# A mixture-of-experts kernel: at least four tiles for expert 0, and an earlier release of the first output buffer

### Which function is being tuned?

```python
logits = einsum(rms_norm(xn) * router_scale / sqrt(F), router_logits)      # xn = layernorm(x)
_, choices = approx_max_k(logits, k=2)
weights = softmax(logits), renormalised over the two choices
sorted_xs = xn[token of each (token, choice), sorted by expert]
gate_out = ragged_dot(sorted_xs, w_gate, group_sizes=tokens_per_expert)    # 512 -> 2 x 512
activation = gelu(gate_out[:, 0]) * gate_out[:, 1]
expert_outputs = ragged_dot(activation, linear, ...) * per_expert_scale    # 512 -> 512
out = x + sum over the two choices of weight * expert_output
```

### Which lines change?

`HEAD` gets a third number, so that the fourth column (tile 3) is known without the table; expert 0's count is raised to at least 512 after group 3; GpSimd issues the gather of tile 3 ahead of its wait for the table and frees `y` for tile 0's output before that too. GpSimd takes half of the one-hots of group 3 (it had a quarter), some steps on ScalarE and VectorE around tiles 0 and 1 swap places, and the queue of weight loads brings the next expert's gate and up weights ahead of the down weights.

```diff
-HEAD = (2, 3)
+HEAD = (2, 3, 4)
...
-    VECTOR_HOTS = [[(0, range(SOME))]] * 2 + [[(0, range(SOME)), (1, range(SOME // 2))]] * 2
-    POOL_HOTS = [[(1, range(SOME))]] * 2 + [[(1, range(SOME // 2, SOME))]] * 2
+    FIRST_CHOICE, SECOND_CHOICE = [(0, range(SOME))], [(1, range(SOME))]
+    VECTOR_HOTS = [FIRST_CHOICE, FIRST_CHOICE, FIRST_CHOICE + [(1, range(SOME // 2))], FIRST_CHOICE]
+    POOL_HOTS = [SECOND_CHOICE, SECOND_CHOICE, [(1, range(SOME // 2, SOME))], SECOND_CHOICE]
...  sync
             with sp.Fori(2, E - 1) as e:
+                load_gate_up(e + 1)
                 load_down(e)
-                load_gate_up(e + 1)
...  gpsimd
         def gather(s, known=NT):
-            at = s if isinstance(s, int) and s < HEAD[1] else column(s)
+            at = s if isinstance(s, int) and s < HEAD[2] else column(s)
...
         def scatter(s):
-            at_least(pool, added, 16 * s)
-            pool.sem_inc(y_free, 1)
+            if not (isinstance(s, int) and s == 0):
+                at_least(pool, added, 16 * s)
+                pool.sem_inc(y_free, 1)
             pool.wait_ge(y_done, s + 2)
...
         hots(3)
         for stored in x_out:
             pool.wait_ge(stored, 16)
+        pool.sem_inc(y_free, 1)
         pool.wait_ge(xn_out[3], 16)
         pool.wait_ge(weight_out[2], 16)
         pool.wait_ge(slot_done, 3)
+        following(3)
         pool.wait_ge(table_done, 1)
         before_last = pool.value_load(table[0:1, LAST_AT:LAST_AT + 1], min_val=2 * E - 2, max_val=NSLOT - 4)
-        following(3)
         scatter(0)
...  scalar, rest
+            tokens_out(2)
             exponent(EARLY, 1)
-            tokens_out(2)
             logits_out(2)
             tokens_out(3)
-            exponent(MID, 2)
+            logits_out(3)
             act.sem_inc(y_done, 1)
             inputs_high(0)
-            logits_out(3)
+            exponent(MID, 2)
             square_gate(0)
...  vector, rest
             hots(2, slice(0, 1))
+            inputs_low(0)
             below_top(MID, 2)
-            inputs_low(0)
             capture(0)
...
             locate(3)
+            at_least_so_many(3, HEAD[2] * P)
             inputs_low(1)
+            gelu(0)
             capture(1)
-            rows_of_slots(2, slice(*HEAD))
-            gelu(0)
+            rows_of_slots(2, slice(*HEAD[0:2]))
             activate(0, 0)
```

### Where does the old version spend its time?

The page is one execution under the profiler, slowest core; times in us unless marked ns, Lnnn a source line. Parts: engine busy times, 40 slices in busy tenths (PEclk is TensorE's granted clock), DMA queues, the critical chain, the costliest instruction groups (busy, mean ns, idle before and its releaser), DMA issues.

```text
span 1094.8 us, 24779 instructions
## 1 busy us (share of the span) xinstructions
PE 1033.0 (94%) x9672; PEld 838.8 (77%) x9673; DVE 646.1 (59%) x1227; ACT 311.3 (28%) x523; POOL 151.4 (14%) x198
## 2 busy tenths in 40 slices
PE   5879999899999999999999999978899999999995
PEld 5768888788888888888888878746778787778784
DVE  4668887764554545454553657787664565564652
ACT  4233334221111212121121122221353454253432
POOL 0000010000000000000000002242333333333332
PEclk9989999999999999999999999989899999999999
DMA  7000030001100100001100422142553554653332
GB/s 263 13 3 10 5 101 2 3 1 59 39 1 3 55 18 26 1 2 59 39 1 1 144 81 83 72 137 88 135 173 59 163 126 96 171 166 64 89 61 44
DMA packets 45157, 72.74 MB, mean 66 GB/s; under 512 B 6433, under 2 KB 14753, under 8 KB 45089
## 3 DMA queue, kind: packets, MB, share of 16 engines
q1 hardware_dynamic: 28576, 43.53, 11.7%
q0 software_dynamic: 7920, 18.76, 9.2%
q10 hardware_dynamic: 8592, 9.44, 2.7%
HBM read 53.56 MB, written 18.16 MB: 66 GB/s over the span
## 4 chain that ended last, share of the span: by engine, by line
PE 76%; DVE 12%; issue 4%; DMA 4%; ACT 3%; POOL 0%; DVEq 0%; ACTq 0%; POOLq 0%; SPq 0%
PE proj L768 13%; PE proj L769 13%; PE proj L770 13%; PE core L1561 6%; PE core L1563 6%; PE core L1562 6%; DMA moe_xg<-xn_dram,moe_place_in 3%; PE proj L161 3%; PE proj L162 2%; PE proj L163 2%; PE core L237 2%; PE core L824 2%; PE core L254 1%; PE turn L811 1%; PE turn L1548 1%
## 5 line engine op out<-in xcount | busy, mean ns | idle before, releaser
L1561 PE MATMUL core<-moe_ew_hi,moe_xgt_hi 128*128 128x512 f32 x280 | 115.7, 413 | 3.2 <-DVE moe_half_gelu L1893 2.2
L1563 PE MATMUL core<-moe_ew_hi,moe_xgt_lo 128*128 128x512 f32 x280 | 111.4, 398 | 0.0
L1562 PE MATMUL core<-moe_ew_lo,moe_xgt_hi 128*128 128x512 f32 x280 | 111.3, 397 | 0.0
L768 PE MATMUL proj<-xt_hi,sa_wq_hi 128*128 128x512 f32 x256 | 102.2, 399 | 0.0
L769 PE MATMUL proj<-xt_lo,sa_wq_hi 128*128 128x512 f32 x256 | 100.0, 391 | 0.0
L770 PE MATMUL proj<-xt_hi,sa_wq_lo 128*128 128x512 f32 x256 | 99.8, 390 | 0.0
L768 PE MATMUL proj<-sa_wo_hi,sa_ot_hi 128*128 128x512 f32 x240 | 97.1, 405 | 0.0
L769 PE MATMUL proj<-sa_wo_lo,sa_ot_hi 128*128 128x512 f32 x240 | 93.6, 390 | 0.0
L770 PE MATMUL proj<-sa_wo_hi,sa_ot_lo 128*128 128x512 f32 x240 | 93.6, 390 | 0.0
L1006 DVE TENSOR_TENSOR sa_qt<-proj,consts 128x512 f32<-128x512 f32 x64 | 44.1, 689 | 77.0 <-PE proj L770 77.0
L1014 DVE TENSOR_TENSOR x<-proj,x 128x512 f32<-128x512 f32 x64 | 43.7, 682 | 68.7 <-PE proj L770 68.6
(11 more groups left out here) (266 smaller groups left out, 2183.9 us busy)
## 6 DMA issues: line engine op xcount, KB each, us to landing
moe_gu_raw<-experts_dram SPq DMA_DIRECT2D x34, 512.0 KB, 7.0
moe_dn_raw<-experts_dram SPq DMA_DIRECT2D x14, 512.0 KB, 5.7
out_dram<-x SPq DMA_DIRECT2D x4, 1024.0 KB, 4.5
x<-x_dram SPq DMA_DIRECT2D x1, 3072.0 KB, 14.3
raw<-aq_dram ACTq DMA_DIRECT2D x3, 1024.0 KB, 5.1
raw<-ao_dram ACTq DMA_DIRECT2D x3, 1024.0 KB, 5.4
xn_dram<-x SPq DMA_DIRECT2D x3, 1024.0 KB, 6.5
raw<-xq_dram ACTq DMA_DIRECT2D x4, 256.0 KB, 6.1
```

The source lines that it names most:

```text
L768: pe.matmul(out, lhs_hi, rhs_hi, start=first, stop=False)
L1561: pe.matmul(to, lhs_hi[:, c, :], piece_hi, start=(c == 0), stop=False)
L1562: pe.matmul(to, lhs_hi[:, c, :], piece_lo, start=False, stop=False)
L1563: mm = pe.matmul(to, lhs_lo[:, c, :], piece_hi, start=False, stop=(c == KC - 1))
```

### What were the times without the change?

| | |
|---|---|
| time, median of 3 runs (lowest to highest) | 1099.79 us (1097.62 to 1100.02) |
| the profiled execution: time / span | 1096.54 us / 1094.8 us |
| TensorE (PE) busy | 1033.0 us, 94% |
| VectorE (DVE) / ScalarE (ACT) / GpSimd (POOL) busy | 59% / 28% / 14% |
| share of PE in the chain that ended last | 76% |
| granted TensorE clock, 757 to 769 us | 0.87 of full |
| PE busy, 757 to 769 us | 6.78 of 12 us |
| PE busy, 781 to 793 us | 11.89 of 12 us |

### What was expected?

TensorE was taken to bound the kernel, starving where the change acts. The terms 0.5 + 5.0 + 1.8 - 1.5 were summed to about 5.5 us less, forecasting 1094.3 us, range 1090.8 to 1097.6 us.

### What happened to the run time?

Change in run time: -1.0%.

| | before | after |
|---|---|---|
| time, median (lowest to highest) | 1099.57 us (1097.62 to 1100.02, 4 runs) | 1088.24 us (1087.24 to 1089.04, 4 runs) |
| profiled execution: time / span | 1096.54 / 1094.8 us | 1087.81 / 1086.0 us |
| TensorE busy | 1033.0 us | 1033.1 us |
| share of TensorE in the chain that ended last | 76% | 88% |
| TensorE's waits for a gather | 11.8 us in 6 | none |

The kernel is 11.3 us faster; the ratio is 0.990, 95% interval 0.988 to 0.992. TensorE does the same work; idle time is what went.

What follows compares the result with a forecast made beforehand.

Steps and rivals of the forecast that it cites:

- the terms of the sum, 0.5 + 5.0 + 1.8 - 1.5: Early gain left, tile 3's gather wait, slower products after it, minus expert 1's weight rounding; given as about 5.5 us less.
- the order of the weight loads: In the queue of weight loads: the changed order was priced at nothing.
- Removing TensorE's wait for the rows of tile 3: At tile 3's gather: issued at about 758, it lands before TensorE asks, removing 4.96 us and most of 1.8 us.
- The early release of the buffer `y`: At the copy of 764.78, which waited for `y` and holds up tile 2's down product: called needed, no separate size.
- GpSimd's doubled share of the one-hots: Group 3, before the last inversion: 3.2 us become about 6.3; nearly all the early 2 us lost, 0.5 us stays.
- products at the lower clock: After the idle stretch at tile 3: nine products 0.43 us apart instead of 0.23; most of 1.8 us saved.
- The swaps at the start: Tiles 0 and 1: gelu(0) 0.8 us earlier, of tile 1's gate product's 2.21 us wait; tile 0 about 1.5 us earlier.
- The rounding of expert 1's weights on VectorE: At tile 3: this 4.63 us of work meets the tile with less slack and gives back about 1.5 us.
- The bound of four tiles for expert 0: Expert 0's tile count: it has five tiles already, so the bound adds no tile.

### Why was the prediction wrong?

**The direction was right, the size was half of what came.** 5.5 us less were forecast, to 1094.3 us (the terms of the sum, 0.5 + 5.0 + 1.8 - 1.5, add up to 5.8); 11.3 us less were measured, 1088.24 us. The main cause of the outcome is a step that was priced at nothing: the order of the weight loads in the queue. With that order alone put into the kernel before, the time fell from 1097.88 to 1089.61 us; with it alone taken out of the kernel after, the time was 1094.95 us and TensorE's five waits for late gathers (7.3 us) were back.

**The step that failed: "the order of the weight loads I price at nothing".** No reason was given for it, and all rows that the prediction names are from before 800 us, where the diff has most of its lines. The list of TensorE's waits over the whole kernel before has 11.8 us for gathers in 6 waits, the 5.0 us at tile 3 being only one; the other five stand at the expert changes, one for each run of the loop that the diff reorders. What the order changes is not what is loaded, nor when it is needed, but when it is asked for: with the down weights first, a wait that ends late held back four loads that could have gone, and six loads of 512 KB went out within 5 us ahead of a gather. The gather took 6.65 us instead of 3.5 with the DMA engines full (share 1.06 over 7 us, against 0.53 after the change), and TensorE asks for the rows 5.2 us after the gather is issued. A kernel with the new order but all six loads held to one burst took 1096.03 us and had the five waits again (6.6 us), which shows the burst as the cause. The waits sum to 6.8 us before, the stretch gave 8.0. Of the other 1.2 us, 1.1 are in TensorE's busy time, 276.5 us in that stretch before and 275.4 with the new order, with as many records and a granted clock of 1.00 in both; what lengthened it is open.

**Removing TensorE's wait for the rows of tile 3: right, as a mechanism.** The 4.96 us of idle time are gone, the gather goes out 3.8 us ahead of the table, and with everything but the load order the kernel is 3.3 us faster by its ratio (1.9 to 4.7). The forecast for this part was 5.5 us, so it was mis-sized too. In the stretch where this part acts, from the inversion of group 0 to the 5th rounding of activations, TensorE took 112.3 us before, 109.8 after, 108.3 with the load order put back and 107.1 with the one-hots shared as before. The early release of the buffer `y`, called needed too, was not tried alone.

**GpSimd's doubled share of the one-hots: the sign was right, the price too low.** From 3.2 us they were forecast to take 6.3 and to end about when TensorE needs them for the last inversion, the product that gives the slots of group 3; 1.5 of the 2 us gained ahead of it were to be lost. They took 7.7 us (748.45 to 756.15), because one of them took 2.41 us instead of 0.6 beside VectorE's subtraction of 751.00 to 753.36. TensorE idled 3.22 us ahead of the inversion (with the one-hots shared as before it did not idle there, and came to the inversion 3.4 us earlier), and the granted clock from 757 to 760 us was 0.50, the lower of its two levels, where it had been 1.00 before the change. The prediction counted 1.8 us for products at the lower clock as saved; they were only moved there. From the 1st to the 5th rounding of activations after gave 0.8 us in all.

**The swaps at the start: one part right, one wrong, and one gain not forecast.** Tile 0 was to start about 1.5 us earlier: in the three kernels of the experiments that have these swaps it did, 46.8 us after the inversion of group 0 instead of 48.4. In the profiled execution after it did not (48.3), because its router products just ahead ran at a granted clock of 0.50 and took 5.30 us instead of 3.60; what lowered the clock in that execution is open. The wait ahead of tile 1's gate product was to shrink by 0.8 us of its 2.21; it was 2.43 us after. Not forecast was that TensorE reached tile 0's gate product with the granted clock at 1.00, where it had been 0.50, and took 3.0 us for it (734.61 to 737.6) instead of 5.5 (732.89 to 738.4). Up to the first rounding of activations after is 1.7 us shorter, and 3.2 us with the load order put back, where 2 us were forecast ahead of the loss at the inversion. Which of the swaps does it was not tried.

**The rounding of expert 1's weights on VectorE (4.63 us), which was to give back 1.5 us: right that it bites, but less than forecast.** TensorE's wait behind it was 0.8 us before and 1.4 after; in the kernel after with the one-hots shared as before, where tile 3 came earlier, it was 3.63 us.

**The bound of four tiles for expert 0 adds no tile: right.** Expert 0 had five tiles, and the scatters from `y` are 34 in both profiles.

### What carries over to other kernels?

Two loads swapped in a queue look free when both arrive long before they are needed. Ask instead what each entry waits for and what it holds back: a queue in order turns a late wait at its head into a burst behind it, and the burst can make a small transfer late that has little slack, here a gather with 1.7 us of it. And before a term is priced at nothing, ask the profile of the whole kernel for the waits that the touched line could end, not only in the stretch with the most changed lines.

When an idle stretch is removed, list what the same engine waits for next; here the inversion (3.22 us) and, with that gone, the rounding of expert 1's weights (3.63 us) stood ready to take most of it.

### What did the runs show of the hardware that was not expected?

A gather of 128 rows by GpSimd landed after 3.5 us in the median. The slowest took 7.0 us before, where six loads of 512 KB went out just ahead of some gathers, and 5.3 us after, with the loads spread. The page "DMA: Bandwidth & Descriptors" of the Trainium skill, section "Queues, rings and completion order", says that each DMA engine serves the queues it has work for in turn, packet by packet. The lateness agrees with sharing of that kind, but no run here separates it from waiting in line.

One of GpSimd's one-hots over 128x128 took 2.41 us where others took 0.59 to 0.62, while VectorE subtracted two 128x1024 operands for 2.36 us; it ended 0.4 us after VectorE did. With the load order put back the same one-hot took 2.41 us again; in the kernel with one burst two of them took 1.60 and 1.51 us. Where GpSimd had only half as many, they were done ahead of the subtraction and none took over 1.02 us. The Trainium skill, page "SBUF — State Buffer", section "SBUF: two separate sides", calls the ports that VectorE and GpSimd share an exclusive lock, which a VectorE operation with two inputs in SBUF can hold against GpSimd. The trace agrees that GpSimd hardly moved in that time and that VectorE lost none of its own (2.36 us before too, with no one-hot beside it); in the kernel with one burst VectorE lost a little (2.58 us). No trace shows whether the one-hot stood still or crept.

In code that is the same in all kernels, the six profiled executions differ by 2.6 us in when they come to the inversion of group 0 (684.51 to 687.12 us). Stretches between marks compare two traces better than that only where the clock was the same: for one load order the last stretch agrees to 0.4 us over three kernels (276.09 to 276.48, and 283.92 to 284.27), but up to the first rounding of activations four kernels with the same start differ by 3.0 us. Two sources are seen: eight router products took 5.30 us at a granted clock of 0.50 after and 3.60 us in the three others, and tile 1's gate product began at a granted clock of 1.00 in the kernel with one burst (1.00 from 741.9 to 744.9 us) and at the lower one with the load order put back (0.55 from 743.4 to 746.4).
